# A transformer layer on 8 cores: entry, routing weights and last tiles rearranged

## The diff under test

Entry: the modulation products come ahead of the last token tile's turn; VectorE copies modT instead of ScalarE; h is formed, split and signalled by batch element, and in another division between the engines; 3 warming calls stand where 7 stood, and the 2 within the turns are gone. Routing: the tanh is turned by TensorE and ScalarE makes both weights as it copies the result, so VectorE's `weights` is gone and 4 transposes fewer are made. Splits: one chunk of the feed-forward (two pieces) goes from VectorE in tile 3 to GpSimd in tile 2. Order of the feed-forward: the wide down products of the last tile of element 0 come one call later, two calls of element 0's tiles 1 and 2 change places, and in element 1 all of tile 4's down products come behind the last up products, with all low ones ahead of all wide ones; for that the last tile's third operand has a place of its own (`last_both`).

```diff
 AFTER_IN_TILE = {2: AFTER_STEPS[1:3], 3: AFTER_STEPS[3:4], 4: AFTER_STEPS[4:5], 5: AFTER_STEPS[5:6], 6: AFTER_STEPS[6:]}
-VECTOR_CHUNKS = AFTER_IN_TILE[2]
+VECTOR_CHUNKS, POOL_AFTER_H_LO = AFTER_STEPS[1:2], AFTER_STEPS[2:3]
...
 
-            def turn_tokens():
+            def turn_tokens(tiles):
                 pe.wait_ge(ident_ready, 1)
-                for t in range(NB * QT):
+                for t in tiles:
                     pe.wait_ge(xn_ready, t + 1)
                     for k in range(KT):
                         last = nc.tensor.transpose(ps_s[k][:, t * P:(t + 1) * P], x_sb[:, t, k * P:(k + 1) * P], ident[:])
                     last.then_inc(xnT_ready, 1)
-                    if t == 1:
-                        warm_up(2)
 
 
...
                     for k in (1, 0):
-                        if part is qk_hi:
-                            pe.wait_ge(h_hi_ready[k], 1)
                         for b in range(NB):
+                            if part is qk_hi:
+                                pe.wait_ge(h_hi_ready[k], b + 1)
                             for t in range(2):
                                 nc.tensor.matmul(pair_bank(0, b)[:, t], part[:, 0, w[t * KT + k]], h_hi[:, k, b * S:(b + 1) * S],
                                                  start=(k == 1 and t == 0 and part is qk_hi), stop=False, skip_group_check=True)
-                for b in range(NB):
-                    for k in range(KT):
-                        pe.wait_ge(h_lo_ready, k + 1)
+                for k in (1, 0):
+                    for b in range(NB):
+                        pe.wait_ge(h_lo_ready[k], b + 1)
                         for t in range(2):
                             last = nc.tensor.matmul(pair_bank(0, b)[:, t], qk_hi[:, 0, w[t * KT + k]], h_lo[:, k, b * S:(b + 1) * S],
-                                                    start=False, stop=(k == KT - 1), skip_group_check=True)
-                    last.then_inc(proj_ready, 1)
+                                                    start=False, stop=(k == 0), skip_group_check=True)
+                        if k == 0:
+                            last.then_inc(proj_ready, 1)
 
...
                 pe.wait_ge(maskT_ready, 2 * q + 2)
-                pe.wait_ge(route, ROUTE * (q + 1))
-                for k in range(2):
-                    for t in range(QT):
-                        last = nc.tensor.transpose(ps_p[:, k * S + t * P:k * S + (t + 1) * P], weight[:, t, k:k + 1].broadcast_to([P, P]), ident[:])
+                pe.wait_ge(tanh_ready, q + 1)
+                for t in range(QT):
+                    last = nc.tensor.transpose(ps_p[:, t * P:(t + 1) * P], tanh_gap[:, t:t + 1].broadcast_to([P, P]), ident[:])
                 last.then_inc(weight_ready, 1)
 
...
+                if (b, f) == (NB - 1, FT - 3):
+                    last.then_inc(last_low_ready, 1)
...
             warm_up(16)
-            turn_tokens()
+            turn_tokens(range(NB * QT - 1))
             pe.wait_ge(silu_ready_c, 1)
             pe.wait_ge(mod_first_loaded, 16)
             first_modulation()
-            warm_up(7)
+            turn_tokens(range(NB * QT - 1, NB * QT))
+            warm_up(3)
             project_first()
             project_values(0)
...
                     up_first(b, 0)
-                    down(b - 1, FT - 1)
+                    down_low(b - 1, FT - 1)
                     up_first(b, 1)
+                    down_wide(b - 1, FT - 1)
                 up_lora(b, 0, 1)
                 if before:
                     lora_down(b - 1)
                 if after:
                     turn_residual(q)
-                up_first(b, 2)
-                up_lora(b, 1, 1)
+                if before:
+                    up_first(b, 2)
+                    up_lora(b, 1, 1)
+                else:
+                    up_lora(b, 1, 1)
+                    up_first(b, 2)
                 if after:
...
                 up_lora(b, 5, 1)
-                down(b, 4)
+                if after:
+                    down(b, 4)
                 up_lora(b, 6, 1)
                 if after:
                     down(b, 5)
-            down_low(NB - 1, FT - 2)
-            down_low(NB - 1, FT - 1)
-            down_wide(NB - 1, FT - 2)
-            down_wide(NB - 1, FT - 1)
+            for f in range(FT - 3, FT):
+                down_low(NB - 1, f)
+            for f in range(FT - 3, FT):
+                down_wide(NB - 1, f)
             lora_down(NB - 1)
 
...
 
+                act.wait_ge(mod_copied, 2)
                 act.wait_ge(xnT_ready, NB * QT)
                 for b in range(NB):
                     cols = slice(b * S, (b + 1) * S)
-                    last = nc.scalar.activation(target[k][:, cols], ps_s[k][:, cols], ACT.Identity,
-                                                scale=modT[:, CA, k, b:b + 1], bias=modT[:, SA, k, b:b + 1])
-                last.then_inc(done[k], 1)
+                    nc.scalar.activation(target[k][:, cols], ps_s[k][:, cols], ACT.Identity,
+                                         scale=modT[:, CA, k, b:b + 1], bias=modT[:, SA, k, b:b + 1]).then_inc(done[k], 1)
 
             def split_values_hi(i):
...
                 act.wait_ge(weight_ready, q + 1)
-                nc.scalar.copy(weightT[q][:].rearrange("p k s -> p (k s)"), ps_p[:]).then_inc(weightT_ready, 1)
+                for k, sign in enumerate((0.5, -0.5)):
+                    last = nc.scalar.activation(weightT[q][:, k, :], ps_p[:, 0:S], ACT.Copy, scale=sign, bias=0.5)
+                last.then_inc(weightT_ready, 1)
 
             def split_a_hi(q, order=range(4)):
...
 
-                at_least(act, down_ready, FT * b + f - 1)
-                nc.scalar.copy(v_hi[k][(f + b) % 2][:], src[:]).then_inc(v_hi_ready[k], 1)
+                if (b, f) != (NB - 1, FT - 1):
+                    at_least(act, down_ready, FT * b + f - 1)
+                elif k < 2:
+                    act.wait_ge(last_low_ready, 1)
+                nc.scalar.copy(v_places_of(b, f, k)[0][:], src[:]).then_inc(v_hi_ready[k], 1)
 
             def split_a2_hi(b):
...
             split_hi(("qk", 0))
-            act.wait_ge(mod_ready, 1)
-            rows = [ps_v[:, n * KT * P:(n + 1) * KT * P].rearrange("p (k c) -> p k c", k=KT)[:, :, 0:NB] for n in range(2)]
-            nc.scalar.copy(modT[:, SA], rows[SA]).then_inc(mod_copied, 1)
-            nc.scalar.activation(modT[:, CA], rows[CA], ACT.Copy, bias=1.0).then_inc(mod_copied, 1)
-            act.wait_ge(mod_copied, 2)
-
             modulate(0, h_hi_by_k, h_hi_ready)
-            act.wait_ge(h_hi_ready[1], 1)
-            modulate(1, xnT, h32_ready)
             split_hi(("vo", 0))
+            modulate(0, xnT, h32_ready)
             split_pair_hi(0, 0)
             split_pair_hi(0, 1)
...
 
-            def modulate(k, target, done):
+            def copy_first_modulation():
+
+                dve.wait_ge(mod_ready, 1)
+                rows = [ps_v[:, n * KT * P:(n + 1) * KT * P].rearrange("p (k c) -> p k c", k=KT)[:, :, 0:NB] for n in range(2)]
+                nc.vector.tensor_copy(modT[:, SA], rows[SA]).then_inc(mod_copied, 1)
+                nc.vector.tensor_scalar(modT[:, CA], rows[CA], 1.0, None, ALU.add).then_inc(mod_copied, 1)
+
+            def modulate(k, b, target, done):
                 dve.wait_ge(mod_copied, 2)
                 dve.wait_ge(xnT_ready, NB * QT)
-                for b in range(NB):
-                    cols = slice(b * S, (b + 1) * S)
-                    last = nc.vector.tensor_scalar(target[k][:, cols], ps_s[k][:, cols], modT[:, CA, k, b:b + 1], modT[:, SA, k, b:b + 1], ALU.mult, ALU.add)
-                last.then_inc(done[k], 1)
-
-            def split_h_lo(k):
-                dve.wait_ge(h_hi_ready[k], 1)
-                dve.wait_ge(h32_ready[k], 1)
-                nc.vector.tensor_tensor(h_lo[:, k, :], xnT[k], h_hi[:, k, :].bitcast(F32), ALU.subtract).then_inc(h_lo_ready, 1)
+                cols = slice(b * S, (b + 1) * S)
+                nc.vector.tensor_scalar(target[k][:, cols], ps_s[k][:, cols], modT[:, CA, k, b:b + 1], modT[:, SA, k, b:b + 1],
+                                        ALU.mult, ALU.add).then_inc(done[k], 1)
+
+            def split_h_lo(k, b):
+                dve.wait_ge(h_hi_ready[k], b + 1)
+                dve.wait_ge(h32_ready[k], NB if k == 0 else b + 1)
+                cols = slice(b * S, (b + 1) * S)
+                nc.vector.tensor_tensor(h_lo[:, k, cols], xnT[k][:, cols], h_hi[:, k, cols].bitcast(F32), ALU.subtract).then_inc(h_lo_ready[k], 1)
 
 
...
 
-            def weights(q):
-
-                dve.wait_ge(tanh_ready, q + 1)
-                for k, sign in enumerate((0.5, -0.5)):
-                    nc.vector.tensor_scalar(weight[:, :, k], tanh_gap[:], sign, 0.5, ALU.mult, ALU.add).then_inc(route, 1)
-
             def step_of_masks(q):
                 dve.wait_ge(maskT_ready, 2 * q + 2)
...
```

(55 more changed lines are left out.)

## The program it belongs to

```python
mod = (_silu(L0_c) @ L0_wmod).reshape(L0_c.shape[0], 6, 1, -1)
sa, ca, ga, sb, cb, gb = (mod[:, 0], mod[:, 1], mod[:, 2], mod[:, 3], mod[:, 4], mod[:, 5])
...
h = _layernorm(x, axis=-1) * (1 + ca) + sa
x = x + ga * _L0_attn_ref(h, L0_attn_w_qkv, L0_attn_w_o)
h = _layernorm(x, axis=-1) * (1 + cb) + sb
x = x + gb * _L0_ffn_ref(h, ...)
# inside the feed-forward
rw, sel = jax.lax.top_k(probs, K)          # K = 2
rw = (rw / rw.sum(axis=-1, keepdims=True))
for k in range(K):
    x1 = base1 + lora1                     # lora1, lora3 from the chosen expert
    x3 = base3 + lora3
    x2 = jax.nn.silu(x1) * x3
    ...
    out = out + (down + lora2) * rw[:, k:k + 1]
```

## The kernel as it stood

| | before |
|---|---|
| time, median of 3 runs | 257.04 us (256.87 to 257.31) |
| profiled execution, its own time | 255.64 us |
| profiled execution, span of the slowest core | 253.8 us (cores: 251.7 to 253.8) |
| TensorE busy | 244.6 us, 96% |
| VectorE busy | 176.6 us, 70% |
| ScalarE busy | 148.4 us, 58% |
| GpSimd busy | 136.7 us, 54% |
| granted TensorE clock, cores 1, 3, 6 / the other five | 0.993 / 1.000 |
| longest span, cores 1, 3, 6 / the other five | 253.8 us / 252.7 us |

### One profiled run, no edit

The page is one execution under the profiler, slowest core; times in us unless marked ns, Lnnn a source line. Parts: engine busy times, 40 slices in busy tenths (PEclk is TensorE's granted clock), DMA queues, the critical chain, the costliest instruction groups (busy, mean ns, idle before and its releaser), DMA issues.

```text
span 253.8 us, 5375 instructions; the slowest of 8 cores (251.7 to 253.8 us)
## 1 busy us (share of the span) xinstructions
PE 244.6 (96%) x1950; PEld 237.9 (94%) x1950; DVE 176.6 (70%) x395; ACT 148.4 (58%) x395; POOL 136.7 (54%) x148
## 2 busy tenths in 40 slices
PE   7999999999999999999999999996999999999994
PEld 7999999999999999999999999996999899999993
DVE  3457787777977778878977877889656675333374
ACT  2276898888887766866585682944255332222231
POOL 2345589988885624624445349648457833333320
PEclk9999999999999999999999999999899999999999
DMA  7999243264550000220200002024000001000001
GB/s 157 270 309 335 93 126 128 83 198 136 153 179 3 0 1 3 83 86 0 85 0 3 1 0 85 1 85 154 11 3 0 3 0 43 3 0 4 1 0 44
DMA packets 5787, 18.19 MB, mean 72 GB/s; under 512 B 896, under 2 KB 1408, under 8 KB 5632
## 3 DMA queue, kind: packets, MB, share of 16 engines
q1 hardware_dynamic: 5616, 17.84, 22.2%
q10 hardware_dynamic: 144, 0.00, 0.0%
HBM read 17.31 MB, written 0.52 MB: 70 GB/s over the span
## 4 chain that ended last, share of the span: by engine, by line
PE 69%; issue 9%; POOL 9%; DVE 7%; DMA 3%; ACT 1%; SPq 0%; POOLq 0%; DVEq 0%
PE ps_s L138 4%; PE ps_s L140 4%; PE ps_o L138 4%; PE ps_s L139 4%; PE ps_q L138 4%; PE ps_q L140 4%; PE ps_q L139 4%; PE ps_o L140 4%; PE ps_o L139 4%; PE ps_v L138 4%; PE ps_k L138 4%; PE ps_k L140 4%; PE ps_k L139 4%; DMA raw_chunk<-heads 3%; PE ps_v L140 3%
## 5 line engine op out<-in xcount | busy, mean ns | idle before, releaser
L1423 POOL TENSOR_TENSOR wsum_lo<-wsum,wsum_hi 128x256 fp32r<-128x256 f32 (+1 forms) x24 | 22.2, 927 | 38.3 <-ACT wsum_hi L883 38.3
L1095 DVE TENSOR_REDUCE negmax<-ps_s 128x2 f32<-128x512 f32 x32 | 21.9, 688 | 15.6 <-PE ps_s L140 15.4
L1446 POOL TENSOR_TENSOR first_weighted<-glu,weightT 128x256 f32<-128x256 f32 x14 | 10.5, 753 | 31.9 <-DVE glu L1228 31.9
L1414 POOL TENSOR_TENSOR qk_lo<-raw_chunk,qk_hi 128x512 fp32r<-128x512 f32 x16 | 20.7, 1296 | 10.7 <-ACT qk_hi L843 10.7
L883 ACT CAST wsum_hi<-wsum 128x256 fp32r<-128x256 f32 (+1 forms) x24 | 11.5, 478 | 23.1 <-DVE wsum L1110 23.0
L866 ACT ACTIVATE probs<-ps_s,negmax 128x256 f32<-128x256 f32 x48 | 22.5, 473 | 3.5 <-DVE negmax L1095 3.5
L1414 POOL TENSOR_TENSOR vo_lo<-raw_chunk,vo_hi 128x512 fp32r<-128x512 f32 x16 | 20.7, 1294 | 5.0 <-ACT vo_hi L843 5.0
L138 PE MATMUL ps_o<-values_hi,vo_hi 128*128 128x256 f32 x64 | 18.4, 287 | 0.3 <-POOL values_lo L1427 0.3
L138 PE MATMUL ps_s<-pair_hi 128*128 128x256 f32 x64 | 18.4, 287 | 0.0
L927 ACT CAST v_hi<-second_weighted 128x256 fp32r<-128x256 f32 x14 | 5.7, 406 | 21.7 <-POOL second_weighted L1446 20.4
L140 PE MATMUL ps_s<-pair_hi,pair_lo 128*128 128x256 f32 x64 | 18.1, 283 | 0.0
(11 more groups left out here) (291 smaller groups left out, 1020.4 us busy)
## 6 DMA issues: line engine op xcount, KB each, us to landing
raw_chunk<-heads SPq DMA_DIRECT2D x15, 512.0 KB, 5.7
raw_chunk<-ffn SPq DMA_DIRECT2D x12, 512.0 KB, 3.9
mod_rest_sb<-mod_rest SPq DMA_DIRECT2D x1, 1024.0 KB, 11.8
x_sb<-x_tok SPq DMA_DIRECT2D x2, 256.0 KB, 3.5
mod_first_sb<-mod_first SPq DMA_DIRECT2D x1, 512.0 KB, 6.8
raw_chunk<-heads SPq DMA_DIRECT2D x2, 256.0 KB, 8.7
x2T<-x_chan SPq DMA_DIRECT2D x1, 512.0 KB, 14.0
yT<-y_out SPq DMA_DIRECT2D x4, 128.0 KB, 1.8
```

Source lines behind the costliest of these rows:

```text
L1095: nc.vector.tensor_reduce(negmax[:, j * QT:(j + 1) * QT], ps_s[j][:].rearrange("p (q s) -> p q s", q=QT), AX.X, ALU.max, negate=True).then ...
L1414: nc.gpsimd.tensor_tensor(lo, source, hi.bitcast(F32), ALU.subtract).then_inc(w_lo_ready, 1)
L1423: nc.gpsimd.tensor_tensor(wsum_lo[:, columns(i)], flat[:, columns(i)], wsum_hi[:, columns(i)].bitcast(F32), ALU.subtract).then_inc(wsum_lo ...
L1446: nc.gpsimd.tensor_tensor(target[:], glu[k][:], weightT[b][:, k, :], ALU.mult).then_inc(weighted[k], 1)
```

## Measured

The kernel now needs 1.0% less time.

| | before | changed |
|---|---|---|
| time, median of the undisturbed runs | 256.87 us (5 runs) | 253.57 us (253.27, 253.57, 254.91) |
| ratio to the kernel before | 1 | 0.9897, 95% interval 0.9865 to 0.993 |
| profiled execution, its own time | 255.64 us | 253.27 us |
| span of its slowest core | 253.8 us | 251.5 us (cores: 249.8 to 251.5) |
| TensorE busy | 244.6 us | 241.7 us |

Two of the five runs of the changed kernel (264.57 and 263.71 us) had one die at a clock of about 0.93 and are left out of the comparison; with them the median of all five is 254.91 us. The kernel became faster by 1.0%, 2.6 us by the ratio, and 5.2 us were forecast.

What follows compares the result with a forecast made beforehand. TensorE, busy 244.6 of 253.8 us, was taken as the bound, with time won only from waits, lower clock or fewer instructions. 2.1 + 1.2 + 0.2 + 0.8 + 0.4 + 0.5 = 5.2 us off 257.04 gave 251.8 us, range 250.4 to 254.0.

Steps and rivals of the forecast that it cites:

- The terms of the routing weights: First batch's feed-forward: 2.1 us of waiting, 1.2 us of lower clock after it and 0.2 us of transposes won.
- the split given to GpSimd: Feed-forward: late_lo, a 2.37 us weight split ahead of VectorE's tanh products, goes to GpSimd; the whole wait should go.
- The 2.1 us wait for the weights: First batch's feed-forward: weight transposes stand behind VectorE's two tanh products; turning the tanh directly removes the whole wait.
- four transposes fewer: Routing weights: four TensorE transposes fewer give 0.2 us.
- 1.2 us for the clock after the wait: Stretch holding the idle time: clock 0.89 over 15 us loses 1.65 us on three cores; 1.2 us counted.
- 0.8 us from the entry, kept: Entry: VectorE copies modT, first projection can start near 11.5 instead of 12.70; h_lo pieces set the pace, 0.8 us kept.
- 0.4 us at the boundary of the batches: Boundary of the batches: the 0.5 us wait for v_lo should be covered by the other projection, 0.4 us.
- 0.5 us in the tail: Tail: the 0.7 us wait for a_lo shrinks as one tile's down work moves behind the last up products, 0.5 us.
- GpSimd's own lateness: Before GpSimd's weighing: 2.7 us more splits make it late, TensorE waits longer, about 258 us; chance of slower 0.03.

## Afterwards

### Why the prediction was wrong by half

The main cause of the measured outcome: taking VectorE's two products away from the path to the routing weights made the whole gain, and the other parts together took a little of it back. With that part alone (TensorE turns the tanh, ScalarE makes both weights) the kernel took 253.24 us, with the whole change 253.63 us, beside 256.31 us of the kernel before on the same chip (ratios 0.9893 and 0.9898); the spans of cores at full clock are 250.54, 251.08 and 252.31 us.

Forecast were 5.2 us, and about 2.6 us came. The terms of the routing weights (2.1 + 1.2 + 0.2 us) gave 3.1 us. The steps that failed are the terms for the entry, the boundary of the batches and the tail, 1.7 us together, and one that the prediction put at nothing: what the split given to GpSimd costs VectorE. All these parts together lost 0.5 us on the cores at full clock.

- **The 2.1 us wait for the weights: right.** From the masks to the weights TensorE took 4.17 us before and 1.94 us after, on every core. Of the four transposes fewer (0.2 us forecast) the two of the second batch are worth 0.24 us (0.38 us from the first transpose to the next matmul before, 0.14 us after) and the two of the first batch next to nothing (0.64 and 0.60 us), as a wait of 0.2 us for a_lo now stands there. With this part alone 0.24 us of a wait for v_lo, the low part of the down products' operand, shows up behind the weights.
- **1.2 us for the clock after the wait: right, somewhat small.** In the traced execution of the kernel before, the 2.1 us of idle time, which every core has, were followed on cores 1, 3 and 6 by a stretch at half clock. Busy time of core 1 of the kernel before, in three stretches:

```profile
170.00:176.80 6.80, 4.74 (x45) 1.00 0.28 90
176.80:180.20 3.40, 3.40 (x19) 0.50 0.32 129
180.20:185.00 4.80, 4.80 (x42) 1.00 0.00 0
```

  For 3.4 us the clock is at 0.50, 1.2 GHz, and TensorE gets 19 instructions out, against 31 on the same core in the same stretch of the changed kernel. Its mean clock over the span is 0.993. In four runs of the kernel before on another chip, of which no trace is kept, 18 of 32 cores had this mean clock, and their spans were 1.44 us longer than the others (253.75 and 252.31 us); with the routing weights alone it was 1 of 32 cores, with the whole change none. As the slowest core sets the time, that is more than half of the 2.7 us won there; 1.2 us are the shorter spans at full clock (252.31 to 251.08 us). The changed kernel is not free of a lowered clock either: in its run of 254.91 us on the first chip two cores had 0.988.
- **0.8 us from the entry, kept: wrong.** The step said that with VectorE copying modT the projection starts near 11.5 us and 0.8 us are kept. The first scores did start 0.85 us earlier (means of eight cores of one execution each; 0.65 us in the later pair, 17.67 against 18.32 us with the old entry). But 0.7 us of that was lost at 34 to 41 us: an addition on 128x4 elements on VectorE took 0.95 us instead of 0.17 us, because it now fell into a split of GpSimd, and values_lo, an operand of TensorE, came late. With that addition moved to a later step 0.6 us of it came back, and half of that was lost again at 64 to 70 us. On core 7 a third cause came first: its third weight chunk was awaited until 18.28 us, and the lead of 1.3 us at the first scores was down to 0.1 us at the first column sums. I took TensorE's lead in the entry for time saved at the end, and did not look at how much slack the other engines had in the steps after it.
- **0.4 us at the boundary of the batches: wrong.** The wait of 0.5 us for v_lo that I put there belongs to the wide down products of tile 5, ahead of the boundary, and not to those of the last tile, which the change put behind another projection: the changed kernel has it too (0.47 us before, 0.45 us after), at the same place of the order. Timeline of its core 1:

```profile
194.56 1.48 POOL L1450 TENSOR_TENSOR a_lo<-a_masked,a_hi 128x512 fp32r<-128x512 f32 x1
...
195.09 1.24 DVE L1248 TENSOR_TENSOR v_lo<-both_weighted,v_hi 128x256 fp32r<-128x256 f32 x1 [0.19 <-ACT v_hi L946]
...
196.38 0.38 PE L138 MATMUL ps_v<-v_hi,late_hi 128*128 128x256 f32 x1 [0.45 <-DVE v_lo L1248]
```

  It is once more a subtraction that takes 1.24 us beside a GpSimd split. The list of waits sums by line and tile and does not say where in the order a wait stands; the timeline would have.
- **0.5 us in the tail: wrong by its size.** The step expected the wait for a_lo to shrink because one tile's down products move behind the last up products. That wait for a_lo did go, but the last low down products now wait for v_lo of the last tile, which is made from the last up products by way of glu, the weighing and v_hi. First the kernel before, core 1:

```profile
249.15 0.38 PE L138 MATMUL ps_v<-a_hi,late_hi 128*128 128x256 f32 x1 [0.70 <-DVE a_lo L1260]
```

  and the changed kernel, core 1:

```profile
243.20 0.39 PE L138 MATMUL ps_o<-v_hi,late_hi 128*128 128x256 f32 x1 [0.56 <-DVE v_lo L1248]
```

  A kernel with the whole change but with one chunk's split left on VectorE, and one with only the routing weights changed, have the same late v_lo in tile 2 and differ behind the weights by the orders at the boundary and in the tail. From there to the last matmul they take 74.03 and 74.11 us, so both orders together gave 0.1 us, where 0.9 us had been forecast.
- **What had no term: the split given to GpSimd.** I counted it as the condition for the whole wait to go, and named only GpSimd's own lateness as a risk. GpSimd had the time: the two pieces took it 3.16 us (2.7 had been put), and it still waited 0.69 us for VectorE before its weighing. What was missing is what its instructions do to VectorE's: v_lo 1.50 us instead of 0.41 us, twice, so the masks came 1.2 us late. With the split put back on VectorE that stage fell from 8.5 to 7.32 us while the one behind the weights grew by 0.5 us: the move cost 0.7 us net. And it was not needed for the wait to go: with only the routing weights changed, the split still on VectorE, masks to weights is 1.94 us too.

In sum, for the cores at full clock: 0.85 us won before the first scores, 0.7 and 1.2 us lost, 2.2 and 0.4 us won, about 1.6 us net in the traced pair of executions. The spans of the later runs say 1.2 us; part of the difference is the smaller lead of the entry there. To that come the 1.4 us of the lowered clock on the cores that had set the time.

### What to carry to other kernels

Before work is moved from VectorE to an idle GpSimd, look at what VectorE runs in that stretch: where it subtracts two tensors in SBUF, each of those instructions can be held until GpSimd's is done (0.41 us became 1.50 us here), and idle time of GpSimd is no sign that the move is free. A lead won early is worth only the slack of every later step: compare the starts of the same TensorE instructions step by step in both traces, and the place where the lead ends names the next limit. And when a change has several parts, run the one that the largest wait points to by itself first; here it was the whole gain.

### What the runs showed of the hardware that I had not expected

- An instruction of VectorE on 128x4 elements took 0.17 us or 0.95 us, depending on whether it met the change from one GpSimd instruction to the next or the middle of one; moved to a stretch in which GpSimd stood still it took 0.16 or 0.17 us on all 16 traced cores. The Trainium skill, SBUF — State Buffer, section "Who interferes with whom", says of a VectorE instruction in a mode that uses both pairs of ports that whichever of it and GpSimd's issues first has the shared pair for its whole instruction; the 0.95 us, which end with GpSimd's split, agree with that. That this addition runs in such a mode is inferred from its time alone.
- The same wait of 2.1 us, at the same place on all eight cores of one execution, was followed by 3.4 us at half clock on three of them and by full clock on the other five. What tells them apart no trace here shows.
